# A two-layer perceiver block: loads, waits and orders rearranged, and the keys' bias set in PSUM by ScalarE

## The edit

The load of `w1` is divided: the part for keys and values goes ahead of the gathered keys, the rest behind them. `keys(0)` moves ahead of `weighted_latents(0)`, and the context's mean goes to bank 1. From chunk 2 on ScalarE copies the bias into banks 2 and 3, and TensorE's products add to it. VectorE waits for the skip product at its first `read_out`. A sum of zeros at the scan's end goes; 18 idle products are put before the last sums. The integer values go to `w1`'s place, so the scales of head 1 are loaded with those of head 0. ScalarE makes the first head's masked queries from PSUM; `query_columns(0)` goes before `queries(1)`.

```diff
@@ -67,7 +67,6 @@
 
 UNITS = B * H
 LAST = UNITS - 1
-SUMS_PE = (0, 1, 2, 3, 4, 5, 6)
 
 
 def on_vector(u, c):
@@ -218,6 +217,7 @@
         conv_w = part(ET * DC).rearrange("p (t k) -> p t k", t=ET)
         conv_b, b_dt, dskip = part(ET), part(ET), part(ET)
         a_log = part(ET * DS).rearrange("p (t s) -> p t s", t=ET)
+        kv_at = taken[0]
         w_kv = part(CH * 2 * D).rearrange("p (c n) -> p c n", c=CH)
         b_k, b_v = part(D), part(CH)
         assert taken[0] == W1
@@ -260,8 +260,7 @@
         vsc = sb("vsc", [P, CH])
         vrs = take([CH])
         ksT = take([NC // 2, P])
-        phase(2 * KEYS)
-        vqb = take([CH, KEYS], BF16)
+        vqb = w1[:, 0:KEYS].bitcast(BF16).rearrange("p (c k) -> p c k", c=CH)
 
 
         w_f1 = w2[:, 0:CH * FF].rearrange("p (c n) -> p c n", c=CH)
@@ -337,7 +336,7 @@
         assert at[0] <= 2 * KEYS
 
         pe_step = sem("pe_step")
-        (QLAT, WABS, MLAT, LAST_TAPS, DLAT, DLIN0, DLIN1, DBC, B_ROWS, Q_PS0, Q_PS1, Q_TR0, Q_TR1, ON_TR0, ON_TR1, VALUE0_MADE, Q_MADE,
+        (QLAT, WABS, MLAT, LAST_TAPS, DLAT, DLIN0, DLIN1, DBC, B_ROWS, Q_PS0, Q_TR0, Q_PS1, Q_TR1, ON_TR0, ON_TR1, VALUE0_MADE, Q_MADE,
          KEYS_MADE, VALUES_MADE, OA_TR0, OA_TR1, LOGITS) = range(1, 23)
         added_out = sem("added_out")
         MIX_OUT, FF_OUT, X_OUT, SA_OUT = range(0, 4 * B, B)
...
@@ -522,11 +523,12 @@
 
             key_rows(0)
             key_rows(1)
+            sp.dma_start(w1[:, kv_at:W1], w1_d[:, kv_at:W1]).then_inc(ld_wkv, 16)
             sp.wait_ge(st_kv, 32)
             for j in range(WIN):
                 sp.dma_start(kvg[1 + j * GQ:1 + (j + 1) * GQ, :, :], kv_scr[:, j, :].rearrange("(g i) k -> i g k", i=GQ))\
                   .then_inc(ld_kvg, 16)
-            sp.dma_start(w1[:, :], w1_d).then_inc(ld_w1, 16)
+            sp.dma_start(w1[:, 0:kv_at], w1_d[:, 0:kv_at]).then_inc(ld_w1, 16)
 
             sp.wait_ge(mla_done, 1)
 
@@ -558,10 +560,9 @@
                   .then_inc(ld_ks[h % 2], 16)
 
             head_scales(0)
+            head_scales(1)
             sp.wait_ge(vq_ready, 4)
             sp.dma_start(w3b, w3_d[:, w3a:W3]).then_inc(ld_w3b, 16)
-            sp.wait_ge(vr_tr, 8)
-            head_scales(1)
             for h in range(2, H):
                 sp.wait_ge(s_read, 8 * (h - 2) + 8)
                 head_scales(h)
@@ -596,7 +597,7 @@
                 pool.wait_ge(got_rows[b], 16)
                 pool.wait_ge(got_rope[b], 16)
 
-            pool.wait_ge(ld_w1, 16)
+            pool.wait_ge(ld_wkv, 16)
             pool.wait_ge(scored, 8)
             pool.tensor_copy(bk3[0:S3, :], b_k[0:S3, :]).then_inc(bk3_part, 1)
             pool.wait_ge(bk3_part, 1)
@@ -616,8 +617,8 @@
                 pool.tensor_scalar(ksc[:, i * CT * H:(i + 1) * CT * H], kmx[:, :], 1.0 / QMAX, 1e-8, ALU.mult, ALU.max)\
                     .then_inc(ksc_made, 1)
 
+            scales_of(0)
             root(1, 0)
-            scales_of(0)
             root(1, 1)
             pool.wait_ge(conv_half, 1)
             for n in range(DC):
@@ -646,23 +647,12 @@
                 pool.tensor_tensor(dbx[:, s], u[:, :, :], bcb[:, n % 4, :].unsqueeze(1).broadcast_to([P, ET, T]), ALU.mult)\
                     .then_inc(dbx_ready, 1)
 
-            def sum_of(i):
-
-                pool.wait_ge(hc_made, 2 * i + 2)
-                pool.wait_ge(hc_used[1], i + 1)
-                pool.tensor_tensor(th[:, :], th[:, :],
-                                   hc[:, 1].rearrange("p t n -> p (t n)"), ALU.add).then_inc(hc_used[1], 1)
-
-            pool.wait_ge(delta_ready, 2)
-            pool.memset(th[:, :], 0.0).then_inc(hc_used[1], 1)
             pool.wait_ge(u_ready, 1)
             for i in range(NC - 1):
                 input_of(i + 1, 0)
                 if i + 2 < NC:
                     scales_of(i + 2)
                 input_of(i + 1, 1)
-                if i not in SUMS_PE:
-                    sum_of(i)
             for b in range(B):
                 root(2, b)
             for b in range(B):
@@ -686,10 +676,7 @@
                 pool.tensor_scalar(qz[h // 8][:, h % 8, :], qT2[:, h // 8, :], hmask[:, h % 8:h % 8 + 1], None, ALU.mult)\
                     .then_inc(qz_pool, 1)
 
-            for b in range(B):
-                pool.wait_ge(qT_sb, b + 1)
-                pool.tensor_scalar(qz[0][:, 0, b * L:(b + 1) * L], qT2[:, 0, b * L:(b + 1) * L], hmask[:, 0:1], None, ALU.mult)\
-                    .then_inc(qz_pool, 1)
+            pool.wait_ge(qT_sb, B)
             query_columns(1)
             for unit in range(UNITS):
                 exponent(unit)
@@ -812,7 +799,7 @@
                 prob_columns(n)
             act.wait_ge(pe_step, MLAT)
             for b in range(B):
-                act.activation(kvg[0:1, b * GB:(b + 1) * GB, :], bank(7, b * KVC, KVC, 0, 1).unsqueeze(1)
+                act.activation(kvg[0:1, b * GB:(b + 1) * GB, :], bank(1, b * KVC, KVC, 0, 1).unsqueeze(1)
                                .broadcast_to([1, GB, KVC]), ACT.Copy, scale=1.0 / NKEY).then_inc(kvm_ready, 1)
             for n in range(2, 4):
                 prob_columns(n)
@@ -840,6 +827,12 @@
                     act.wait_ge(kt_ps, i)
                 act.activation(kint.rearrange("p t d -> p (t d)"), tq_f, ACT.Identity, bias=cst[:, 315:316]).then_inc(kint_ready, 1)
 
+            def key_bias(i):
+
+                act.wait_ge(k_scaled, i)
+                act.activation(ps[:, 2:4, :].rearrange("p a (t d) -> p (a t) d", d=D),
+                               b_k[:, :].unsqueeze(1).broadcast_to([P, CT, D]), ACT.Copy).then_inc(bias_set, 1)
+
             def key_columns(i):
 
                 act.wait_ge(kt_ps, i + 1)
@@ -850,6 +843,7 @@
             columns(1, 0)
             columns(1, 1)
             key_columns(0)
+            act.wait_ge(ld_wkv, 16)
             act.wait_ge(ld_w1, 16)
             act.wait_ge(conv_half, 1)
 
@@ -895,6 +889,7 @@
                 link(act.activation(th[:, m * 512:(m + 1) * 512], th[:, m * 512:(m + 1) * 512], ACT.Exp, scale=-1.0))
             for m in range(2):
                 act.activation(th[:, m * 512:(m + 1) * 512], th[:, m * 512:(m + 1) * 512], ACT.Ln, bias=1.0).then_inc(sp_ln, 1)
+            key_bias(2)
             act.wait_ge(aneg_ready, 1)
             act.wait_ge(delta_ready, 2)
 
@@ -919,6 +914,8 @@
                 decay(i + 1, 1)
                 for m in range(CH):
                     values_of(i + 1, m)
+                if i + 3 < NC:
+                    key_bias(i + 3)
                 if i + 2 < NC:
                     integers(i + 2)
             act.wait_ge(ks_ps, 1)
@@ -955,6 +952,8 @@
             def query_columns(b):
 
                 act.wait_ge(pe_step, (Q_TR0, Q_TR1)[b])
+                act.activation(qz[0][:, 0, b * L:(b + 1) * L], bank((4, 7)[b], 0, L // 2).bitcast(BF16), ACT.Identity,
+                               scale=hmask[:, 0:1]).then_inc(q_first, 1)
                 act.activation(qT2[:, :, b * L:(b + 1) * L], bank((4, 7)[b], 0, L).bitcast(BF16).rearrange("r (c q) -> r c q", c=CH),
                                ACT.Copy).then_inc(qT_sb, 1)
 
@@ -1160,12 +1159,12 @@
             def attended(b):
 
                 if b == 0:
+                    key_maxima(0)
+                    scaled_keys(0)
+                else:
                     dve.wait_ge(ld_w1, 16)
                     taps = w1[:, conv_at:conv_at + ET * DC + ET]
                     dve.tensor_scalar(taps, taps, 0.5, None, ALU.mult).then_inc(conv_half, 1)
-                else:
-                    key_maxima(0)
-                    scaled_keys(0)
                 dve.wait_ge(mla_out, b + 1)
                 ins = dve.tensor_tensor(xres[:, b, :], bank(b, 0, D), xres[:, b, :], ALU.add)
                 if b == B - 1:
@@ -1232,7 +1231,6 @@
                                          op0=ALU.max, op1=ALU.add).then_inc(delta_ready, 1)
             dve.wait_ge(delta_ready, 2)
             dve.tensor_tensor(u_f, delta_f, xc[:, :], ALU.mult).then_inc(u_ready, 1)
-            dve.wait_ge(skip_read, 1)
             dve.wait_ge(z_gate, 1)
             dve.wait_ge(u_ready, 1)
             dve.wait_ge(pe_step, B_ROWS)
@@ -1255,7 +1253,9 @@
 
                 dve.wait_ge(h_ready, 2 * i + s + 1)
                 if i:
-                    dve.wait_ge(hc_used[s], i + s)
+                    dve.wait_ge(hc_used[s], i)
+                elif s == 0:
+                    dve.wait_ge(skip_read, 1)
                 dve.wait_ge(c_ps, i + 1)
                 dve.tensor_tensor(hc[:, s], hst[:, s, :].rearrange("p (t n) -> p t n", t=ET),
                                   bank(5, s * T, T).unsqueeze(1).broadcast_to([P, ET, T]), ALU.mult).then_inc(hc_made, 1)
@@ -1349,6 +1349,8 @@
 
                 h, b, slot = u // B, u % B, u % 3
                 if c == 0:
+                    if u == 2:
+                        dve.wait_ge(vr_tr, 8)
                     if u >= 3:
                         dve.wait_ge(p_ready, u - 2)
                     if b == 0:
```

(54 more changed lines are left out.)

## What the kernel has to compute

```python
# layer 0: windowed latent attention, a selective scan, a feed-forward
kv_c = kv @ W_kvc; q_c = q @ W_dq                        # 16 heads of 128, windows of 9 keys
scores = (q_nope . k_nope + q_rope . k_rope) * scale; attn = softmax(where(good, scores, -1e30))
x = x + (attn @ v) @ W_o
xp, z = split(W_in @ layernorm(x)); xc = silu(conv(xp)); delta = softplus(W_dt @ dt + b_dt)
h_t = exp(delta * A) * h_(t-1) + delta * B_t * xc        # 16 states of 512 channels
y = (sum over states of h * C + xc * Dp) * silu(z);      x = x + W_out @ y
x = x + W2 @ gelu(lookup(W1 @ layernorm(x)))
# layer 1: attention over all 4096 context keys, 16 heads of 16, with rounding to integers
q = fq_sym(layernorm(x) @ Wq + bq)
k, v = split(cond @ Wkv + bkv); k = fq_sym(k, per row and head); v = fq_sym(v, per column)
attn = fq_unsigned(softmax(q . k)); x = x + (attn @ v) @ Wp + bp
# then a self-attention of pairs and a feed-forward with routed experts
```

## The kernel as it stood

| what | us |
|---|---|
| median of three runs | 457.8 (455.82 to 461.06) |
| the profiled execution, its own time | 456.92 |
| its span in the profile | 454.7 |
| TensorE busy | 410.1 (90%) |
| VectorE busy | 363.9 (80%) |
| ScalarE busy | 308.8 (68%) |
| GpSimd busy | 105.9 (23%) |
| TensorE clock granted, mean | 0.985 |

### Profiler output for the unedited kernel

One profiled execution on the slowest core, in us unless ns is written; L12 is line 12 of the kernel. 1 busy time (PEld: TensorE's weight loads), 2 busy tenths in 40 slices (PEclk: granted clock), 3 DMA queues, 4 the chain that ended last, 5 costly groups with the idle time before them and its releaser, 6 DMA issues.

```text
span 454.7 us, 9348 instructions
## 1 busy us (share of the span) xinstructions
PE 410.1 (90%) x3814; PEld 308.5 (68%) x3854; DVE 363.9 (80%) x593; ACT 308.8 (68%) x394; POOL 105.9 (23%) x180
## 2 busy tenths in 40 slices
PE   8989889999999999799859889899888888888897
PEld 4778667865566554367527777777777777775586
DVE  2936643688999999888889999999999999955442
ACT  3256915579666667352888999999999999951120
POOL 4100030223555444000236333331111111100000
PEclk9999969999999999899989999999999999999999
DMA  7897920601100100079293554444444444000000
GB/s 273 291 398 250 189 119 1 255 3 46 25 23 27 32 14 0 0 255 438 106 368 140 196 219 190 190 187 186 187 186 186 187 188 186 3 1 0 2 0 23
DMA packets 13060, 63.32 MB, mean 139 GB/s; under 512 B 5946, under 2 KB 8666, under 8 KB 9562
## 3 DMA queue, kind: packets, MB, share of 16 engines
q1 hardware_dynamic: 12442, 59.19, 35.2%
q0 software_dynamic: 576, 3.54, 2.1%
HBM read 61.58 MB, written 1.15 MB: 138 GB/s over the span
## 4 chain that ended last, share of the span: by engine, by line
PE 43%; DVE 35%; issue 9%; DMA 7%; ACT 3%; SPq 2%; POOL 1%; DVEq 0%; POOLq 0%; ACTq 0%
DVE arena L1358 16%; DVE w L1358 8%; PE ps L1648 6%; PE ps L1748 6%; PE ps L1639 5%; DVE arena L1368 4%; PE ps L2014 3%; DMA w<-in_w 3%; PE ps L1534 2%; DMA arena<-in_segg 2%; PE ps L1688 2%; DMA arena<-ks_scr 2%; PE ps L2025 2%; DMA kv_scr<-arena 1%; PE ps L1890 1%
## 5 line engine op out<-in xcount | busy, mean ns | idle before, releaser
L1358 DVE CUSTOM_DVE_ANT_0 arena<-ps,arena 128x1024 f32<-128x1024 f32 x88 | 108.3, 1281 | 0.0
L1867 PE MATMUL ps<-arena 128*128 128x512 bf16 x216 | 68.2, 382 | 21.7 <-DVE arena L1358 18.5
L977 ACT ACTIVATE arena<-arena 128x4096 uint8<-128x4096 f32 x21 | 78.0, 3713 | 4.1 <-POOL arena L682 4.0
L1890 PEld LDWEIGHTS ps<-cst,arena 128*128 128x128 f32 x512 | 63.4, 141 | 24.8 <-issue 0.9
L1890 PE MATMUL ps<-cst,arena 128*128 128x128 f32 x512 | 77.3, 274 | 0.8 <-ACT arena L991 0.8
L1903 PE MATMUL ps<-vrow,arena 128*128 128x16 f16 x1024 | 59.7, 169 | 0.7 <-DVE arena L1368 0.6
L1903 PEld LDWEIGHTS ps<-vrow,arena 128*128 128x128 f16 x1024 | 53.2, 97 | 2.6 <-DVE arena L1368 1.3
L1358 DVE CUSTOM_DVE_ANT_0 w<-ps,arena 128x1024 f32<-128x1024 f32 x40 | 49.7, 1281 | 2.3 <-DMA arena<-ks_scr 2.3
L991 ACT ACTIVATE arena<-ps 128x512 f32<-128x512 f32 x91 | 47.4, 587 | 3.7 <-PE ps L1890 3.7
L1902 PE MATMUL ps<-vrow,arena 128*128 128x16 f16 x728 | 47.6, 170 | 0.2 <-ACT arena L991 0.2
L1902 PEld LDWEIGHTS ps<-vrow,arena 128*128 128x128 f16 x728 | 44.9, 96 | 0.3 <-ACT arena L991 0.3
(11 more groups left out here) (271 smaller groups left out, 694.5 us busy)
## 6 DMA issues: line engine op xcount, KB each, us to landing
arena<-ks_scr SPq DMA_DIRECT2D x16, 2048.0 KB, 7.6
arena<-in_w SPq DMA_DIRECT2D x1, 4488.0 KB, 17.3
arena<-in_columns SPq DMA_DIRECT2D x4, 1024.0 KB, 9.0
w<-in_w SPq DMA_DIRECT2D x1, 2927.0 KB, 12.9
arena<-in_w0b SPq DMA_DIRECT2D x1, 2560.0 KB, 18.5
arena<-in_w SPq DMA_DIRECT2D x1, 2048.0 KB, 7.9
arena<-in_fill SPq DMA_DIRECT2D x1, 2048.0 KB, 8.2
arena<-bc_scr SPq DMA_DIRECT2D x14, 128.0 KB, 3.1
```

Source lines behind the costliest of these rows:

```text
L977: act.activation(out8[:, :, 0], s_sb[u % 3], ACT.Exp, bias=nb[:, u % 3:u % 3 + 1], accum_out=zall[:, u:u + 1]).then_inc(p_ready, 1)
L1358: dve.tensor_tensor_reduce(s_sb[slot][:, keys], ps[:, 2 * (c % 2):2 * (c % 2) + 2, :].rearrange("p a n -> p (a n)"), ksb[h % 2][:, keys], ...
L1867: mm = pe.matmul(bank(2 * (c % 2) + m, 0, 512), qz[h // 8][:, h % 8, b * L:(b + 1) * L], kT[:, h // 8, k:k + 512], start=True, stop=True)
L1890: mm = pe.transpose(bank(4 + n % 3, k * P, P), words[:, w:w + P], ident)
```

## Measured

The edit saved 2.9% of the run time.

The changed kernel takes 444.79 us, the median of four runs (444.05 to 446.15), against 457.88 us for the kernel before (four runs, 455.82 to 461.06). The ratio is 0.9712, with a 95% interval of 0.965 to 0.9773. The profiled execution took 444.33 us, with a span of 442.2 us; before they were 456.92 and 454.7.

A forecast was written before the change was run, and what follows sets the result against it. The prediction saw four binding places: first attention, scan (TensorE and VectorE limits close together), scan's end, large attention. 4.8 + 2.8 + 1.7 + 1.3 = 10.6 us off 457.8 gave 447.2 us, between 443.5 and 452.

The forecast's parts named there:

- the four places: First attention 4.8 us, the scan 2.8, the scan's end 1.7, the large attention 1.3: forecast gains.
- the largest term: First attention: `keys(0)` moves into the wait ahead of `weighted_latents(0)`, work behind it can follow `attended(0)`; 4.8 us off.
- The scan: 2.8 us forecast: Scan: ScalarE's copies free TensorE of bias products, VectorE's first input loses its skip-product wait; 2.8 us taken.
- two parts: Scan: bias products off TensorE, 2.5 us in six chunks; VectorE's 1.97 us wait for the skip product gone.
- a cap of 3.7 us: Scan: by VectorE's 1.7 us of idle time, the whole gain cannot exceed 3.7 us.
- The scan's end: 1.7 us forecast: Scan's end: four passes of a sum, 3.68 us at clock 0.57, take about 1.9 kept awake; 1.7 us.
- The large attention: 1.3 us forecast: Large attention: unit 2's 2.26 us wait for head 1's scales goes, query order costs about 0.9; 1.3 us.
- 0.9 us lost to a new order of the query products: Large attention: the second query product stands behind `query_columns(0)`, which costs about 0.9 us.
- three terms: Forecast gains in the first attention (4.8 us), the scan (2.8 us) and the large attention (1.3 us).

## Looking back

### Why the prediction was right, and where its reasons were not

The forecast was 447.2 us, between 443.5 and 452; the time is 444.79, so 13.1 us were gained where 10.6 were forecast. The direction was right, and each of the four places gave a gain of about the size forecast. The step that failed is the explanation of the largest term: 4.8 us in the first attention were put down to work that vanishes into a wait, and most of what came there was TensorE's clock. That the sum for this place came out near the measured 5.2 is luck.

**The main cause: TensorE is kept busy, and so fast, in the first attention.** This stage gave 5.2 of the 12.5 us by which the traces differ, about 3.0 of them from TensorE's clock; with 1.7 us at the scan's end, 4.7 us are clock. Before, the granted clock from 58 to 65 us was 0.55, near 1.2 of 2.4 GHz, and 16 products took 6.74 us; ahead of them TensorE had idled for 1.08 and 0.87 us, with small products between. After, the keys of chunk 0 lie there, the clock is 1.00, and the same products take 3.72 us. With the keys alone moved back the kernel took 450.81 us, and 446.91 with 12 idle products in their place: products that compute nothing recovered 3.0 us in that stage, and the stretch behind them ran at the upper level again. The Trainium skill, page "TensorE: Matmul & The Clock Gate", section "Part 1: The HAM clock gate", says that the throttled state is the default and that activity releases it; the 0.55 and 1.00 with the same products behind an idle and a busy stretch agree. With the keys moved back one run took 445.67 us at a mean clock of 0.996, while three others took 450.6 to 451.6 at 0.985 to 0.989. The same section of the Trainium skill says that the number of slow products at a kernel's start varies from run to run of one kernel. Whether these four runs differ for that reason, no run here shows.

**The first attention: right size, wrong make-up.** The forecast took 4.8 us: about 4 us of keys that vanish into the wait for the gathered keys, and 0.8 us of waiting for GpSimd's bias split. In truth the keys, 3.9 us long, and the new order of the loads put the products on the gathered keys back by 2.8 us (54.5 to 57.3 us, once the 0.7 us of the earlier start are taken off), so that only 1.1 us net were hidden. With the 0.8 us and 3.0 us of clock, and 0.3 between, this makes the 5.2. The slow clock stood in the trace of the kernel before, but the forecast counted it at the scan's end only. The divided load by itself brought nothing: with the keys in their old place and the load divided, the gathered keys came 1.6 us later than before the change, and the stage ended 5.6 us later than after it. How much of the 2.8 us the loads cost when the keys lie ahead isn't shown, as TensorE is then busy when the gathered keys land.

**The scan: 2.8 us forecast, 3.2 measured.** The forecast named two parts, TensorE's bias products that ScalarE replaces and VectorE's wait for the skip product. Both are real: with the bias products back on TensorE the kernel took 446.90 us, 2.1 more, and with VectorE's wait for the skip product back 446.88, also 2.1 more. The forecast also set a cap of 3.7 us, by VectorE's idle time, and that is how the gain came out: what VectorE waits is what the scan loses. Before, it waited 1.97 us at its first input and 1.3 us for TensorE's keys, 3.3 in all; after, it waits for neither, and 3.2 us are gained. Its waits for the keys, before and then with the bias products back on TensorE (engine and line, what it waited for, us in total, times, longest):

```profile
DVE arena L1150 <- PE ps L1639: 1.3, 2, 0.8
...
DVE arena L1146 <- PE ps L1639: 2.0, 3, 0.8
```

A step takes TensorE 11.48 us before and 11.04 after, and VectorE, where it doesn't wait, 10.60; so VectorE catches up with TensorE's steps of 11.48, and the sooner it starts, the more it waits for their keys. That is why the parts are 2.1 and 1.9 us in the traces when each is taken back alone, but 3.2 together. ScalarE's copy takes 1.03 us. In the second step it ends 0.6 us before TensorE begins the keys that add to it; only in the first step does TensorE wait for it, 0.2 us.

**The scan's end: 1.7 us forecast and measured.** Four passes fell from 3.68 to 1.99 us, as forecast. Without the 18 idle products, and with everything else in place, they took 3.75 us and the kernel 449.06, 4.3 more. So the idle products bring the gain, not the removed sum of zeros. That the loss was above 1.7 has two parts: the next passes were slow too (2.58 instead of 1.88 us), which makes 2.5 us at the scan's end, and in that trace a later stage ran with a slow clock, another 1.7 us.

**The large attention: 1.3 us forecast, 1.7 measured.** The forecast had a wait gone and 0.9 us lost to a new order of the query products. The wait for the second head's scales was 2.26 us, and all of it is gained; with this load late again the kernel took 447.62 us, 2.8 more. From the output product behind the scan to the first maxima 0.6 us were lost, not 0.9, with the second query product now behind the turned queries of the first batch, as forecast; this order was not tried alone.

**What is left of the difference.** 0.4 us each from three terms make 1.2; 0.7 us of the traces' difference lie ahead of every edit, and 0.6 between the traces' 12.5 and the medians' 13.1.

**What stays open.** In two of the profiled variants, keys moved back and no idle products at the scan's end, 40 products of the experts near the kernel's end took 10.6 us instead of 8.9, with a granted clock of 0.71 to 0.77 in a 5 us stretch. In the others and in the kernel before, they did not. Neither edit touches that stage, and no run tells what decides it. The kernel before had mean clocks of 0.974 to 0.989 in fourteen runs beside these experiments, the changed kernel 0.996 to 1.0 in four, so some of the 13.1 us may be dips of this kind which the two traces don't hold. The changed kernel itself took 444.05 and 444.33 us at a mean clock of 1.0, and 445.26 and 446.15 at 0.996.

### What to carry to other kernels

Look at the granted clock of each short stretch before giving a wait its price: 7 us at 0.55 cost 3 us here although TensorE counted as busy. Work that is moved into such a wait pays twice, by what it hides and by the clock behind it, and idle products that run in the wait show which of the two it was. Where two engines fill the steps of a loop, relieving the one gained at most what the other had waited: 3.3 us of waits here, 3.2 us gained.

### What the runs showed of the hardware

- The clock fell after short idle times. Ahead of the stretch at 0.55 in the kernel before, TensorE was idle for 1.08 us and 0.87 us, with 64 products of 2.09 us in all between. At the scan's end it was 0.57 behind 2.51 us of idle time, and 4.32 us of idle time there gave the same slow passes (3.75 us, against 1.99 behind idle products).
- The fall isn't the same in all runs of one kernel: three runs with the keys moved back took 450.56 to 451.64 us at a mean clock of 0.985 to 0.989, and one took 445.67 us at 0.996.
- A slow clock cost nothing in one place. The third dip of the kernel before lies behind VectorE's wait for the scales of head 1, and came back with that wait when the scales were loaded late again. The windows, before and in that run (stretch, its length, busy us of the engines as above, then granted clock, DMA share, GB/s):

```profile
233.00:239.00 6.00, 3.56 (x16) 2.15 (x15) 4.70 (x8) 4.48 (x4) 1.17 (x2) 0.72 0.89 370
...
223.00:229.00 6.00, 3.52 (x16) 2.14 (x15) 4.60 (x8) 4.40 (x3) 1.16 (x2) 0.72 0.83 356
```

  From the start of unit 2 to the experts' products both took 194.37 us (234.30 to 428.67, and 224.40 to 418.77), and so did the changed kernel without the dip (221.82 to 416.19).
- GpSimd's subtraction in the bias split took 1.68 us after the change and 0.66 before. After, it runs beside a VectorE multiplication of two SBUF operands; before, VectorE was idle at that time. The timeline of the kernel after:

```profile
47.98 1.48 DVE L1127 TENSOR_TENSOR vrow<-vrow,arena 128x1168 f32<-128x1168 f32 x1
...
48.31 1.68 POOL L604 TENSOR_TENSOR arena<-w,arena 96x256 f32<-96x256 f32 x1
```

  VectorE's operation ends at 49.46, GpSimd's at 49.99, 0.53 us later, where GpSimd's takes 0.66 undisturbed. A cast of GpSimd took 1.55 us instead of 0.39 in the same way, from 51.71 on, beside a VectorE operation of two SBUF operands from 51.63 to 53.01. The Trainium skill, page "SBUF — State Buffer", section "SBUF: two separate sides", says that a VectorE operation with two SBUF inputs and a GpSimd operation that reads SBUF exclude each other on a shared pair of ports; this row agrees. It cost nothing, as the split was done at 53.3 us, in time for the keys.
